# A graph layer's segment sums: 145 slot tiles a bucket in place of 150, a ring of four one-hot batches, and ScalarE's squares issued one batch ahead

## The chip, the cores and the metric

One core of a Trainium2 chip runs the whole program. The metric is the device time of one execution in microseconds; each time is given as the median of several executions.

## The reference

The program applies a layer norm and a relu to 12,500 nodes of 16 features, runs two message-passing layers over 412,500 edges, and adds the result to the input. Cut to what matters here:

```python
w = relu(edge_attr @ w1 + b1) @ w2 + b2          # per edge, E x 320
x = node_attr[dst]                               # gather
msg_s = einsum('ei,eij->ej', x, wa) * inv        # layer 1: 16 scalars ...
msg_v = einsum('ei,eij,ec->ejc', x, wb, sh1)     # ... and 4 vectors of 3
out = segment_sum(msg, src, N) / max(count, 1)   # layer 1: 28 columns and a count
...                                              # batch norm over the nodes
msg = (path_a + path_b) / sqrt(20)               # layer 2: 16 columns
node1 = segment_sum(msg, src, N) / max(count, 1) # then batch norm, x + node1
```

The change concerns the two `segment_sum`s.

## The kernel before

After a preparation (about 0.9 ms), each layer has a first and a second phase. The **first phase** walks over 403 steps of 1,024 edges, computes the messages, sorts each half step by receiving bucket, and sends the sorted messages by an indirect DMA to a table `mail` in HBM. There are 25 buckets of 500 nodes (`IN_BUCKET`). A bucket owns `ROOM` = 3840 rows of `mail`, and each row has five slots (`SLOTS`), one message each. A message is kept as three bf16 parts (85 columns with the count in layer 1, 48 in layer 2), with two columns that give its node's number in the bucket.

The **second phase** sums a bucket. Its 3840 rows are 30 rows on each of 128 partitions, so 150 "slot tiles" of 128 messages. For each tile a 128x500 bf16 one-hot matrix `spread_hot` says which node of the bucket each message belongs to, and one matmul adds `mail_in[tile].T @ spread_hot[tile]` into PSUM (`tally_ps`). The work of a bucket is cut twice:

- into 6 chunks of 5 rows (25 tiles): one DMA from `mail` to `mail_in` (`open_mail` on SP, three buffers), and one VectorE instruction that adds the two number columns into `number` (two buffers);
- each chunk into 5 batches of 5 tiles. `spread_hot` has two batches of room. VectorE makes four one-hots of a batch (`tensor_scalar` with `is_equal`, L1746). ScalarE makes the fifth from two instructions: `Square` of ramp minus number into `off_by` (L1238), then `Relu(1 - off_by)` into `spread_hot` (L1242). TensorE (`tally`, L1453) waits for both and runs five matmuls.

A semaphore `tallied` counts finished batches; VectorE and ScalarE may write batch n once batch n-2 is tallied. After a bucket, ScalarE copies the 85x500 or 48x500 sums out of PSUM (`move_tally`, L1225), TensorE turns and joins them with 8 small matmuls (`join`, L1468), and ScalarE moves that into `total` (`move_total`, L1229); all this is done inside the next bucket's first and second chunk. Bucket 0 is written out, and buckets 1 to 24 are a loop of 12 turns with two buckets each; all engines run this loop on their own and branch at its end (L930).

All of these tiles lie in one SBUF area `arena`, so the profile names `spread_hot` and `mail_in` "arena", and `tally_ps` "weight_ps".

Of the kernel before, what the change touches and what calls it, by code (L numbers as in the profile page):

```python
# [38 lines left out]
F32 = mybir.dt.float32  # L39
BF16 = mybir.dt.bfloat16  # L40
# [3 lines left out]
ALU = mybir.AluOpType  # L44
# [3 lines left out]
P = 128  # L48
# [40 lines left out]
SLOTS = 5  # L89
# [5 lines left out]
ROOM, LEAST = 3840, 3328  # L95
# [5 lines left out]
PER_CHUNK, CHUNKS_IN = 5, 6  # L101
BATCH = 5
BATCHES = PER_CHUNK * SLOTS // BATCH
# [6 lines left out]
assert BUCKETS * BUCKET_COLS == NODE_COLS and CHUNKS * CH_GROUPS == GROUPS and ROOM == P * PER_CHUNK * CHUNKS_IN  # L110
assert BATCHES * CHUNKS_IN % 2 == 0 and CHUNKS_IN % 3 == 0 and BUCKETS % 2 == 1

# [600 lines left out]
def edge_layer(nc, a, dram, keep, total, layer):  # L713
# [18 lines left out]
    with ExitStack() as ctx:  # L732
        def sb(name, shape, dt):
            return ctx.enter_context(nc.sbuf_tensor(f"{name}_{layer}", shape, dt))
# [27 lines left out]
        mail_in = carve(2560, 3 * PER_CHUNK * SLOTS * RC, BF16).rearrange("p (o s k) -> p o s k", o=3, k=RC)  # L762
# [22 lines left out]
        number = sb("number", [P, 2, PER_CHUNK * SLOTS], F32)  # L785
        off_by = sb("off_by", [P, 2, IN_BUCKET], BF16)
# [147 lines left out]
        def both_ways(eng, by_mail, one_by_one):  # L934
# [9 lines left out]
        spread_hot = one_hot[:].rearrange("p c t k -> p (c t k)")[:, 0:2 * BATCH * IN_BUCKET].rearrange(  # L944
            "p (o s k) -> p o s k", o=2, k=IN_BUCKET)
        settled_ps = comb_ps[0:NODE_PARTS, 0:BUCKET_COLS * W].rearrange("p (c k) -> p c k", k=W)

        with nc.Block() as block:
            @block.sync
            def _(sp):  # L950
# [58 lines left out]
                def open_mail(b, odd):  # L1009
                    for k in range(CHUNKS_IN):  # L1010
                        after(sp, tallied, (b * CHUNKS_IN + k - 2) * BATCHES)
                        sp.sem_inc(gate, 1)
                        sp.dma_start(
                            mail_in[:, k % 3, :, :].rearrange("p s k -> p (s k)"),
                            mail[bass.ds(b * ROOM, ROOM), :].rearrange("(p r) k -> p r k", p=P)[
                                :, k * PER_CHUNK:(k + 1) * PER_CHUNK, :].rearrange("p r k -> p (r k)")
                        ).then_inc(opened[k % 3], 16)
# [142 lines left out]
            def _(act):  # L1160
# [16 lines left out]
                def by_mail():  # L1177
# [54 lines left out]
                    def spread_last(b, odd, k, i):  # L1232
                        m = k * BATCHES + i
                        n = b * CHUNKS_IN * BATCHES + m
                        at = (i + 1) * BATCH - 1
# [6 lines left out]
                        nc.scalar.activation(spread_hot[:, m % 2, BATCH - 1, :], off_by[:, m % 2, :], ACT.Relu,  # L1242
                                             bias=1.0, scale=-1.0).then_inc(spread_by_act, 1)

                    def settle(b, odd):
                        for k in range(CHUNKS_IN):
                            for i in range(BATCHES):
                                spread_last(b, odd, k, i)
                                if not (isinstance(b, int) and b == 0):
                                    if k == 0 and i == 0:  # L1250
                                        move_tally(b - 1, 1 - odd)
                                    if k == 1 and i == 0:
                                        move_total(b - 1)
# [75 lines left out]
            def _(pe):  # L1329
# [23 lines left out]
                def by_mail():  # L1353
# [90 lines left out]
                    def tally(b, odd):  # L1444
                        after(pe, tally_out, b - 1)
                        for k in range(CHUNKS_IN):
                            for i in range(BATCHES):
                                m = k * BATCHES + i
# [3 lines left out]
                                for j in range(BATCH):  # L1452
                                    mm = nc.tensor.matmul(tally_ps[0:PARTS, odd, 0:IN_BUCKET],  # L1453
                                                          mail_in[:, k % 3, i * BATCH + j, 0:PARTS],
                                                          spread_hot[:, m % 2, j, :],
                                                          start=(m == 0 and j == 0),
                                                          stop=(m == CHUNKS_IN * BATCHES - 1 and j == BATCH - 1))
# [76 lines left out]
            def _(dve):  # L1534
# [51 lines left out]
                def by_mail():  # L1586
# [146 lines left out]
                    def count_mail(b, odd):  # L1733
                        for k in range(CHUNKS_IN):
                            n = b * CHUNKS_IN + k
                            dve.wait_ge(opened[k % 3], (b * (CHUNKS_IN // 3) + k // 3 + 1) * 16)
                            after(dve, tallied, (n - 1) * BATCHES)
                            after(dve, spread_by_act, (n - 1) * BATCHES)
                            nc.vector.tensor_tensor(number[:, k % 2, :], mail_in[:, k % 3, :, PARTS],  # L1739
                                                    mail_in[:, k % 3, :, PARTS + 1], ALU.add).then_inc(numbered, 1)  # L1740
                            dve.wait_ge(numbered, n + 1)
                            for i in range(BATCHES):
                                m = k * BATCHES + i
                                after(dve, tallied, b * CHUNKS_IN * BATCHES + m - 1)
                                for j in range(BATCH - 1):
                                    ins = nc.vector.tensor_scalar(  # L1746
                                        spread_hot[:, m % 2, j, :], ramp[:, 0:IN_BUCKET],
                                        number[:, k % 2, i * BATCH + j:i * BATCH + j + 1], None, ALU.is_equal)
                                ins.then_inc(spread, 1)
# [401 lines left out]
```

## Time and profile before

| | us |
|---|---|
| median of 3 executions | 8155.0 (8152.99 to 8168.82) |
| the profiled execution | 8165.01, of which span 8163.0 |
| second phase of layer 1 | about 3217 to 4293 |
| second phase of layer 2 | about 7066 to 8129 |

PE is TensorE (PEld its weight loads), DVE VectorE, ACT ScalarE, POOL GpSimd, SP SyncE. A line of the profile such as "x8" merges several instructions; its second number is then the time from the first one's start to the last one's end.

### The profile page before, as it was taken

Reading aid. Unit: us, or ns where it says so; the run is one execution under the profiler, and the core shown is the slowest. Engines: PE = TensorE matmul, PEld = TensorE weight load, DVE = VectorE, ACT = ScalarE, POOL = GpSimd, SP = SyncE. Lnnn points to the kernel's source line nnn. Section 1 sums busy time; section 2 is a strip of 40 time slices with the busy share of each in tenths; the row PEclk is TensorE's granted clock in tenths of the full one; section 3 lists DMA queues with packets and bytes.
Section 4 is the critical chain, followed back from the end, with each engine's and each line's share of the span. In section 5 each row is a group of like instructions: output and inputs, shape, how many; then the busy total and the mean of one; then the engine's idle time right before and its main releaser. Section 6 shows DMA issues by size and latency. Waiting matters only on the chain. (4 is left out here: it accounts for less than half of the span.)

```text
span 8163.0 us, 317467 instructions
## 1 busy us (share of the span) xinstructions
PE 6957.1 (85%) x97278; PEld 4415.8 (54%) x97278; DVE 7239.0 (89%) x22202; ACT 3929.2 (48%) x9204; POOL 1773.2 (22%) x2436
## 2 busy tenths in 40 slices
PE   1783888888888888888885999999999999888887
PEld 1311666666666665333333777777777777533332
DVE  7798999999999998787886999999999999887887
ACT  0000444444444445888881333333333333588887
POOL 0000333333333332000001333333333333200000
PEclk9999999999999999999997999999999999999999
DMA  4003555555555554222223666666666666411111
GB/s 169 2 1 138 181 186 186 186 185 181 186 187 186 186 187 159 78 80 78 78 78 115 196 196 196 196 195 196 196 196 196 196 196 196 128 46 45 46 46 43
DMA packets 633610, 1166.14 MB, mean 143 GB/s; under 512 B 312398, under 2 KB 315821, under 8 KB 632394
## 3 DMA queue, kind: packets, MB, share of 16 engines
q1 hardware_dynamic: 568205, 1020.74, 41.1%
q0 software_dynamic: 64480, 142.48, 4.9%
q14 instruction: 165, 1.35, 0.1%
q10 hardware_dynamic: 720, 0.92, 0.0%
q8 instruction: 40, 0.66, 0.0%
HBM read 729.13 MB, written 434.15 MB: 143 GB/s over the span
## 5 line engine op out<-in xcount | busy, mean ns | idle before, releaser
L1088 POOL DMA_INDIRECT mail<-arena,dest_idx x1612 | 1595.8, 990 | 3367.8 <-ACT arena L1206 3334.8
L1453 PE MATMUL weight_ps<-arena 128*85 128x500 bf16 (+1 forms) x7500 | 1865.4, 381 | 251.2 <-ACT arena L1242 160.0
L1746 DVE TENSOR_SCALAR arena<-ramp,number 128x500 bf16<-128x500 f16 x6000 | 1691.4, 347 | 385.2 <-PE weight_ps L1453 294.2
L1422 PE MATMUL sort_ps<-parts,arena 128*128 128x100 bf16 x32240 | 1727.5, 207 | 340.2 <-DVE arena L1704 298.3
L1422 PEld LDWEIGHTS sort_ps<-parts,arena 128*128 128x128 bf16 x32240 | 1537.1, 96 | 508.0 <-issue 474.1
L1704 DVE TENSOR_SCALAR arena<-ramp,pos 128x640 bf16<-128x640 f16 x4836 | 1585.5, 391 | 0.0
L1672 DVE TENSOR_TENSOR arena<-weight_ps,factor 128x240 f32<-128x240 f32 (+1 forms) x3224 | 1322.7, 441 | 215.1 <-DVE factor L1575 186.0
L1453 PEld LDWEIGHTS weight_ps<-arena 128*85 128x85 bf16 (+1 forms) x7500 | 733.9, 112 | 1361.0 <-issue 919.8
L1405 PE MATMUL weight_ps<-arena,hidden 64*128 64x120 f32 (+1 forms) x12896 | 1334.8, 319 | 95.9 <-DVE arena L1672 60.2
L1181 ACT ACTIVATE hidden<-hid_ps,b_sb 128x512 f32<-128x512 f32 x806 | 553.8, 687 | 1783.4 <-PE hid_ps L1336 1783.4
L1205 ACT COPY dest_idx<-dest 128x1 uint32 (+1 forms) x1612 | 308.7, 192 | 1921.7 <-PE sort_ps L1422 1839.9
L1680 DVE TENSOR_REDUCE parts<-arena 128x80 f32<-128x480 f32 (+1 forms) x1612 | 1180.3, 732 | 27.7
L1405 PEld LDWEIGHTS weight_ps<-arena,hidden 64*128 64x128 f32 x12896 | 975.2, 186 | 263.7 <-issue 145.1
L1238 ACT ACTIVATE off_by<-ramp,number 128x500 bf16<-128x500 f16 x1500 | 1050.3, 700 | 119.1 <-DVE number L1739 81.8
L1242 ACT ACTIVATE arena<-off_by 128x500 bf16<-128x500 bf16 x1500 | 929.7, 620 | 88.3 <-PE weight_ps L1453 22.2
L1336 PE MATMUL hid_ps<-attr,w_sb 64*64 64x512 f32 x3224 | 876.0, 620 | 0.0
L1206 ACT CAST arena<-sort_ps 128x440 bf16<-128x440 f32 (+1 forms) x1612 | 708.1, 439 | 0.0
L1390 PE MATMUL key_ps<-slot_nodes,key_w 128*64 128x24 bf16 x29016 | 601.3, 181 | 6.1 <-DMA key_w<-turned_parts 4.1
L1390 PEld LDWEIGHTS key_ps<-slot_nodes,key_w 128*64 128x64 bf16 x29016 | 525.2, 113 | 72.9 <-issue 7.3
L1940 POOL MEMSET ones_n<- 125x128 f32 x2 | 0.4, 206 | 2161.0 <-POOLq L2093 2161.0
L1197 ACT COPY arena<-key_ps 128x480 f32<-128x480 f32 (+1 forms) x806 | 420.2, 521 | 96.7 <-PE key_ps L1390 19.7
L1363 PEld LDWEIGHTS comb_ps<-at_slot,window 128*96 128x96 bf16 x806 | 96.4, 120 | 668.3 <-issue 668.3
(218 smaller groups left out, 4281.6 us busy)
## 6 DMA issues: line engine op xcount, KB each, us to landing
hots<-arena SPq DMA_DIRECT2D x403, 640.0 KB
arena<-hots SPq DMA_DIRECT2D x403, 640.0 KB
attr<-in_attr SPq DMA_DIRECT2D x1612, 96.0 KB
place_row<-place_rows SPq DMA_DIRECT2D x403, 256.0 KB
arena<-mail SPq DMA_DIRECT2D x150, 550.0 KB, 3.6
arena<-mail SPq DMA_DIRECT2D x150, 312.5 KB, 2.9
mail<-arena,dest_idx POOLq DMA_INDIRECT x1612, 3.9
window<-node SPq DMA_DIRECT2D x403, 33.0 KB
```

Source lines behind the costliest of these rows:

```text
L1088: nc.gpsimd.indirect_dma_start(mail[:, :], bass.IndirectOffsetOnAxis(dest_idx[:, 2 * s.odd + c:2 * s.odd + c + 1], 0), box[:, 2 * s.odd + ...
L1238: nc.scalar.activation(off_by[:, m % 2, :], ramp[:, 0:IN_BUCKET], ACT.Square, bias=number[:, k % 2, at:at + 1], scale=-1.0).then_inc(sprea ...
L1242: nc.scalar.activation(spread_hot[:, m % 2, BATCH - 1, :], off_by[:, m % 2, :], ACT.Relu, bias=1.0, scale=-1.0).then_inc(spread_by_act, 1)
L1336: mm = nc.tensor.matmul(hid_ps[lo:lo + HID, :], w1[lo:lo + HID, :], attr[lo:lo + HID, s.odd, :], start=True, stop=True)
L1390: mm = nc.tensor.matmul(key_ps[HID * h:HID * h + HID, o * PAIRS * NEAR:(o + 1) * PAIRS * NEAR], key_w2[:, o, :], slot_nodes[:, s.odd, h * ...
L1405: mm = nc.tensor.matmul(edge_ps[:, j % 2, h, :], hidden[rows_of, s.odd, j * P:(j + 1) * P], node_key[rows_of, s.odd, j, :], start=True, st ...
L1422: mm = nc.tensor.matmul(sort_ps[:, k * SORTED:(k + 1) * SORTED], one_hot[:, c * (1 + s.odd), t, k * P:(k + 1) * P], upper[:, s.odd, c * PA ...
L1453: mm = nc.tensor.matmul(tally_ps[0:PARTS, odd, 0:IN_BUCKET], mail_in[:, k % 3, i * BATCH + j, 0:PARTS], spread_hot[:, m % 2, j, :], start= ...
L1672: nc.vector.tensor_tensor(keyed[:, j // 2, :, j % 2, :, :], edge_ps[:, j % 2, :, :].rearrange("p h (o c) -> p h o c", c=CW), by_tile.unsqu ...
L1680: nc.vector.reduce_sum(parts[:, s.odd, :, 0:OUT].rearrange("p (h g j) o -> p h g j o", h=2, g=2)[:, :, g, :, :], keyed[:, g, :, :, :, :], ...
L1704: ins = nc.vector.tensor_scalar(one_hot[:, c * (1 + s.odd), t, :], ramp[:], s.cols(pos, c * PAIRS + t, 1), None, ALU.is_equal)
L1746: ins = nc.vector.tensor_scalar(spread_hot[:, m % 2, j, :], ramp[:, 0:IN_BUCKET], number[:, k % 2, i * BATCH + j:i * BATCH + j + 1], None, ...
```

## The change

`ROOM` falls from 3840 to 3712 rows, 29 a partition, in chunks of 5, 5, 5, 5, 5 and 4 rows: 145 tiles. A five-row chunk is now four batches of 6, 6, 6 and 7 tiles, the last chunk four of 5, so a bucket has 24 batches in place of 30. `spread_hot` holds four batches, `number` and `off_by` three buffers each. In each batch ScalarE still makes the last one-hot, and VectorE the rest: 24 and 121 a bucket (before: 30 and 120). ScalarE issues the square of batch m+1 ahead of the relu of batch m, within a bucket. `mail_in` moves in the arena to make room, and the zeroed tail of each bucket in `mail` shrinks from 512 to 384 rows.

```diff
-ROOM, LEAST = 3840, 3328
+ROOM, LEAST = 3712, 3328
-PER_CHUNK, CHUNKS_IN = 5, 6
-BATCH = 5
-BATCHES = PER_CHUNK * SLOTS // BATCH
+CHUNK_ROWS = (5, 5, 5, 5, 5, 4)
+PER_CHUNK, CHUNKS_IN = CHUNK_ROWS[0], len(CHUNK_ROWS)
+IN_BATCHES = {5: (6, 6, 6, 7), 4: (5, 5, 5, 5)}
+BATCHES, BATCH = 4, 7
+SPREADS = 4
...
-                    def spread_last(b, odd, k, i):
+                    def square_last(b, k, m, at):
                         after(act, numbered, b * CHUNKS_IN + k + 1)
-                        after(act, spread_by_act, n - 1)
-                        nc.scalar.activation(off_by[:, m % 2, :], ramp[:, 0:IN_BUCKET], ACT.Square,
-                                             bias=number[:, k % 2, at:at + 1], scale=-1.0).then_inc(spread_square, 1)
+                        after(act, spread_by_act, n - 2)
+                        nc.scalar.activation(off_by[:, m % 3, :], ramp[:, 0:IN_BUCKET], ACT.Square,
+                                             bias=number[:, k % 3, at:at + 1], scale=-1.0).then_inc(spread_square, 1)
+                    def spread_last(b, m, count):
                         after(act, spread_square, n + 1)
-                        after(act, tallied, n - 1)
+                        after(act, tallied, n - SPREADS + 1)
...
+                        for at, (k, m, first_of, count) in enumerate(every):
+                            if m == 0:
+                                square_last(b, k, m, first_of + count - 1)
+                            if m + 1 < len(every):
+                                next_k, next_m, next_first, next_count = every[at + 1]
+                                square_last(b, next_k, next_m, next_first + next_count - 1)
+                            spread_last(b, m, count)
+                            if not (isinstance(b, int) and b == 0):
+                                if m == 1:
+                                    move_tally(b - 1, 1 - odd)
+                                if m == BATCHES:
+                                    move_total(b - 1)
...
-                            after(dve, tallied, (n - 1) * BATCHES)
-                            after(dve, spread_by_act, (n - 1) * BATCHES)
+                            after(dve, spread_by_act, (n - 2) * BATCHES)
...
-                                after(dve, tallied, b * CHUNKS_IN * BATCHES + m - 1)
-                                for j in range(BATCH - 1):
+                                after(dve, tallied, b * CHUNKS_IN * BATCHES + m - SPREADS + 1)
+                                for j in range(count - 1):
```

VectorE's program in the loop, at the head of a chunk, before (each row is an instruction in program order; "x3" stands for three alike, "waits" names semaphores):

```order
L1746 TENSOR_SCALAR arena<-ramp,number 128x500 x3
L1739 TENSOR_TENSOR number<-arena 128x25 [waits spread_by_act_1,tallied_1,opened1_1]
L1741 REGISTER_ALU
L117 REGISTER_ALU [waits numbered_1]
L1746 TENSOR_SCALAR arena<-ramp,number 128x500 [waits tallied_1]
```

and now:

```order
L1765 TENSOR_SCALAR arena<-ramp,number 128x500 x5
L120 ISA [waits opened1_1]
L1758 TENSOR_TENSOR number<-arena 128x25 [waits spread_by_act_1]
L1761 REGISTER_ALU
L120 REGISTER_ALU [waits numbered_1]
L1765 TENSOR_SCALAR arena<-ramp,number 128x500 [waits tallied_1]
L1765 TENSOR_SCALAR arena<-ramp,number 128x500 x4
```

The batches are longer, and the wait of `number` for `tallied` is gone. ScalarE's program where the loop's turn begins, before:

```order
L1242 ACTIVATE arena<-off_by 128x500 [waits tallied_1,spread_square_1]
L930 UNCONDITIONAL_BRANCH
L930 ISA
L117 ISA [waits numbered_1]
L1238 ACTIVATE off_by<-ramp,number 128x500 [waits spread_by_act_1]
L117 REGISTER_ALU
L1242 ACTIVATE arena<-off_by 128x500 [waits tallied_1,spread_square_1]
L1225 COPY tally_sb<-weight_ps 85x500 [waits tallied_1]
```

and now:

```order
L1257 ACTIVATE arena<-off_by 128x500 [waits tallied_1,spread_square_1] x2
L936 UNCONDITIONAL_BRANCH
L936 ISA
L120 ISA [waits numbered_1]
L1250 ACTIVATE off_by<-ramp,number 128x500 [waits spread_by_act_1]
L120 REGISTER_ALU [waits numbered_1]
L1250 ACTIVATE off_by<-ramp,number 128x500 [waits spread_by_act_1]
L120 REGISTER_ALU
L120 REGISTER_ALU [waits spread_square_1]
L1257 ACTIVATE arena<-off_by 128x500 [waits tallied_1]
L1250 ACTIVATE off_by<-ramp,number 128x500 [waits spread_by_act_1,numbered_1]
```

Two squares now stand ahead of the first relu, and the last two relus of a bucket stand together. Where batch m+1 is the first of a chunk, its square waits for that chunk's `number`, and the relu of the chunk before stands behind it.

## Rows read from the trace of the kernel before

**Rows 1.** Windows: busy time by engine and instructions in both second phases, granted clock

```profile
core 0: us, PE busy (x) PEld busy (x) DVE busy (x) ACT busy (x) POOL busy (x), PEclk, DMA share, GB/s
3217.00:4293.00 1076.00, 953.41 (x3942) 421.47 (x3942) 862.85 (x3150) 951.15 (x1549) 0.00 (x0) 0.97 0.26 78
7066.00:8129.00 1063.00, 948.77 (x3942) 357.85 (x3942) 863.80 (x3150) 950.27 (x1549) 0.00 (x0) 0.98 0.17 45
```

**Rows 2.** Line L1225, the tally copy, one a bucket, in parts of both layers

```profile
L1225 ACT COPY tally_sb<-weight_ps x9: 552/552/553, 3432.9 to 3778.1; 85x500 f32<-85x500 f32 x9
L1225 ACT COPY tally_sb<-weight_ps x10: 551/552/552, 7405.0 to 7789.5; 48x500 f32<-48x500 f32 x10
```

**Rows 3.** Waits in layer 1's second phase: total us, times, longest

```profile
DVE arena L1746 <- PE weight_ps L1453: 169.6, 309, 5.8
PE weight_ps L1453 <- ACT arena L1242: 89.7, 139, 10.6
ACT off_by L1238 <- DVE number L1739: 29.6, 102, 8.2
ACT off_by L1238 <- issue: 23.9, 11, 2.3
ACT arena L1242 <- issue: 20.2, 11, 2.5
```

**Rows 4.** Timeline, steady state: start, us, engine, instructions [idle before]

```profile
3619.57 0.20 DVE L1739 TENSOR_TENSOR number<-arena 128x25 f32<-128x25 bf16 x1
3619.90 2.30 DVE L1746 TENSOR_SCALAR arena<-ramp,number 128x500 bf16<-128x500 f16 x8
...
3626.35 0.71 ACT L1238 ACTIVATE off_by<-ramp,number 128x500 bf16<-128x500 f16 x1 [0.17 <-DVE number L1739]
3627.10 0.62 ACT L1242 ACTIVATE arena<-off_by 128x500 bf16<-128x500 bf16 x1
3627.62 0.70 ACT L1238 ACTIVATE off_by<-ramp,number 128x500 bf16<-128x500 f16 x1
3627.82 6.30 PE L1453 MATMUL weight_ps<-arena 128*85 128x500 bf16 x25 [0.24 <-ACT arena L1242]
3628.35 0.62 ACT L1242 ACTIVATE arena<-off_by 128x500 bf16<-128x500 bf16 x1
...
3629.08 2.38 DVE L1746 TENSOR_SCALAR arena<-ramp,number 128x500 bf16<-128x500 f16 x8 [0.33 <-PE weight_ps L1453]
...
3632.90 0.71 ACT L1238 ACTIVATE off_by<-ramp,number 128x500 bf16<-128x500 f16 x1 [0.17 <-DVE number L1739]
```

**Rows 5.** Timeline: two batches without a pause on PE, then TensorE's join

```profile
3611.19 2.28 PE L1453 MATMUL weight_ps<-arena 128*85 128x500 bf16 x10 [0.26 <-DVE arena L1746]
...
3613.31 0.95 PE L1468 MATMUL comb_ps<-gather_parts,tally_sb 85*125 85x29 f32 x8
...
3614.40 0.26 ACT L1229 COPY total<-comb_ps 125x116 f32 x1 [0.79 <-PE comb_ps L1468]
```

**Rows 6.** Whole trace, lines L1746, L1238, L1242: ns min/median/max

```profile
L1746 DVE TENSOR_SCALAR arena<-ramp,number x6000: 339/346/354, 3217.2 to 8126.7; 128x500 bf16<-128x500 f16 x194
L1238 ACT ACTIVATE off_by<-ramp,number x1500: 694/696/715, 3217.2 to 8125.6; 128x500 bf16<-128x500 f16 x188
L1242 ACT ACTIVATE arena<-off_by x1500: 619/620/622, 3217.9 to 8126.4; 128x500 bf16<-128x500 bf16 x188
```

**Rows 7.** Timeline of ACT and PE, the loop's turn in layer 1

```profile
3600.67 0.62 ACT L1242 ACTIVATE arena<-off_by 128x500 bf16<-128x500 bf16 x1
3603.33 0.71 ACT L1238 ACTIVATE off_by<-ramp,number 128x500 bf16<-128x500 f16 x1 [2.04 <-issue]
3605.19 0.62 ACT L1242 ACTIVATE arena<-off_by 128x500 bf16<-128x500 bf16 x1 [1.15 <-issue]
...
3605.91 5.02 PE L1453 MATMUL weight_ps<-arena 128*85 128x500 bf16 x15 [3.23 <-ACT arena L1242]
```

**Rows 8.** Timeline of DVE, the loop's turn in layer 2

```profile
7613.90 1.13 DVE L1746 TENSOR_SCALAR arena<-ramp,number 128x500 bf16<-128x500 f16 x4
7617.28 0.21 DVE L1739 TENSOR_TENSOR number<-arena 128x25 f32<-128x25 bf16 x1 [2.25 <-PE weight_ps L1453]
7617.62 2.17 DVE L1746 TENSOR_SCALAR arena<-ramp,number 128x500 bf16<-128x500 f16 x8
```

**Rows 9.** Windows around the turn of Rows 7

```profile
3602.70:3606.00 3.30, 0.09 (x1) 0.12 (x2) 1.13 (x4) 1.52 (x3) 0.00 (x0) 1.00 0.57 173
3606.00:3609.00 3.00, 3.00 (x9) 1.29 (x9) 1.05 (x4) 2.94 (x6) 0.00 (x0) 0.53 0.01 3
```

**Rows 10.** Line L1013, the loads of `mail_in`: issue to landing

```profile
L1013 SPq DMA_DIRECT2D arena<-mail  x300: 327/333/650, 3212.9 to 8109.0; - x150
...
DMA to landing us min/median/max: 2.7/3.5/5.8
```

More of the change, by code:

```diff
@@ L109 @@
 MAIL_ROWS = BUCKETS * ROOM + 4 * P
-assert BUCKETS * BUCKET_COLS == NODE_COLS and CHUNKS * CH_GROUPS == GROUPS and ROOM == P * PER_CHUNK * CHUNKS_IN
-assert BATCHES * CHUNKS_IN % 2 == 0 and CHUNKS_IN % 3 == 0 and BUCKETS % 2 == 1
+assert BUCKETS * BUCKET_COLS == NODE_COLS and CHUNKS * CH_GROUPS == GROUPS and ROOM == P * sum(CHUNK_ROWS)
+assert BATCHES * CHUNKS_IN % SPREADS == 0 and BATCHES * CHUNKS_IN % 3 == 0 and CHUNKS_IN % 3 == 0 and BUCKETS % 2 == 1
+assert all(len(b) == BATCHES and sum(b) == r * SLOTS for r, b in IN_BATCHES.items())
 def after(eng, sem, value):
@@ L784, in edge_layer @@
         ramp = sb("ramp", [P, SLOTS * P], F16)
-        number = sb("number", [P, 2, PER_CHUNK * SLOTS], F32)
-        off_by = sb("off_by", [P, 2, IN_BUCKET], BF16)
+        number = sb("number", [P, 3, PER_CHUNK * SLOTS], F32)
+        off_by = sb("off_by", [P, 3, IN_BUCKET], BF16)
         tally_sb = sb("tally_sb", [PARTS, 2, IN_BUCKET], F32)
@@ L943, in edge_layer, with batches @@
         tally_ps = weight_ps[:, 0, :, :]
-        spread_hot = one_hot[:].rearrange("p c t k -> p (c t k)")[:, 0:2 * BATCH * IN_BUCKET].rearrange(
-            "p (o s k) -> p o s k", o=2, k=IN_BUCKET)
+        def batches(k):
+            first_of, out = 0, []
+            for count in IN_BATCHES[CHUNK_ROWS[k]]:
+                out.append((k * BATCHES + len(out), first_of, count))
+                first_of += count
+            return out
         settled_ps = comb_ps[0:NODE_PARTS, 0:BUCKET_COLS * W].rearrange("p (c k) -> p c k", k=W)
@@ L1240, in spread_last @@
+                    def spread_last(b, m, count):
+                        n = b * CHUNKS_IN * BATCHES + m
                         after(act, spread_square, n + 1)
[L1241 to L1242 removed]
+                        after(act, tallied, n - SPREADS + 1)
+                        nc.scalar.activation(spread_hot[:, m % SPREADS, count - 1, :], off_by[:, m % 3, :], ACT.Relu,
@@ L1243, in spread_last @@
                                              bias=1.0, scale=-1.0).then_inc(spread_by_act, 1)
                     def settle(b, odd):
[L1246 to L1253, printed above, removed]
+                        every = [(k, *of) for k in range(CHUNKS_IN) for of in batches(k)]
@@ L1446, in tally @@
                         for k in range(CHUNKS_IN):
-                            for i in range(BATCHES):
-                                m = k * BATCHES + i
+                            for m, first_of, count in batches(k):
                                 after(pe, spread, b * CHUNKS_IN * BATCHES + m + 1)
@@ L1451, in tally @@
                                 pe.sem_inc(gate, 1)
-                                for j in range(BATCH):
+                                for j in range(count):
                                     mm = nc.tensor.matmul(tally_ps[0:PARTS, odd, 0:IN_BUCKET],
-                                                          mail_in[:, k % 3, i * BATCH + j, 0:PARTS],
-                                                          spread_hot[:, m % 2, j, :],
+                                                          mail_in[:, k % 3, first_of + j, 0:PARTS],
+                                                          spread_hot[:, m % SPREADS, j, :],
                                                           start=(m == 0 and j == 0),
-                                                          stop=(m == CHUNKS_IN * BATCHES - 1 and j == BATCH - 1))
+                                                          stop=(m == CHUNKS_IN * BATCHES - 1 and j == count - 1))
                                 mm.then_inc(tallied, 1)
```

25 lines of the change are left out of this document (14 added, 11 removed).

## The prediction

> **What bounds the kernel now.** I read the windows of the two second phases first: 1076 and 1063 us, together 2139 of the 8165 us of the profiled execution [rows 1]. The change touches nothing else that takes time, so this is the whole stake. TensorE is busy 953 us of layer 1's 1076, ScalarE 951, VectorE 863, so no busy share names the bound. The waits do. VectorE waits 170 us for TensorE, TensorE waits 90 us for ScalarE's relu (L1242), and ScalarE's own idle time is short and goes to VectorE's `number` and to "issue" [rows 3]. The chain ends at ScalarE.
>
> The timeline shows its pace. Square to relu takes 0.73 to 0.75 us start to start (3627.62 to 3628.35), because the relu reads the square's result; relu to square takes 0.52 (3627.10 to 3627.62), the time for which the relu really holds the engine. So one batch costs 1.25 us, while TensorE starts 25 matmuls in 6.30 us, one batch each 1.26, where it could run faster. At the chunk's end the square waits for the new `number`, and the whole chunk takes 3632.90 - 3626.35 = 6.55 us [rows 4]. Six chunks are 39.3, the copies of tally and total about 1.5: 40.8 us a bucket. The tally copies stand 345.2 / 8 = 43.15 us apart in layer 1 and 384.5 / 9 = 42.72 in layer 2 [rows 2]; the rest, 4.7 and 3.8 us per turn of the loop (two buckets), is lost at the turn. In layer 1 ScalarE stands there with nothing to wait for, 23.9 / 11 = 2.2 us before a square and 20.2 / 11 = 1.8 before a relu [rows 3]; one such turn is in [rows 7]. In layer 2 VectorE is the late one: from the last one-hot's start (7613.90 + 3 x 0.26) to `number` at 7617.28 is 2.6 us in place of 0.26 [rows 8]. TensorE's pause is followed by a stretch at a granted clock of 0.53, so most of it at the lower of its two levels, 1.2 GHz [rows 9].
>
> **The change, part by part.** A bucket must be priced on each engine.
>
> *VectorE.* Eight one-hots without a pause take 2.17 us, so the pitch is (2.17 - 0.346) / 7 = 0.26 us, also across a batch boundary whose wait is already met [rows 6, 8]. 121 of them are 31.5 us. `number` puts 0.33 us ahead of each chunk's first one-hot (3619.57 to 3619.90) [rows 4]: 6 x 0.33 = 2.0. Sum 33.5 us a bucket.
>
> *TensorE.* Ten matmuls over a batch boundary take 2.28 us: (2.28 - 0.375) / 9 = 0.212 us each. 145 are 30.7, the join 0.95 [rows 5]: 31.7 us, five tiles or 1.1 us fewer than before, though that does not count unless TensorE paces.
>
> *ScalarE.* 24 pairs in place of 30. How closely two independent instructions follow each other is shown for relu to square (0.52), not for square to relu without the dependence. The bounds are 0.52 and today's 0.73, so a pair is 1.04 to 1.25 us and 24 are 25.0 to 30.0, with the two copies (0.55 and 0.26) [rows 2, 5] 25.8 to 30.8 us. I take 28, nearer the middle, as the square itself lasts 76 ns longer than the relu [rows 6]. At either end it is below VectorE's 33.5. The Trainium skill (ScalarE: Activation LUTs, What ACT_TABLE_LOAD costs) gives an ACTIVATE with a pointer bias 280 ns + 0.833 ns per element and lets back-to-back ones overlap by 93 ns; by that a square would hold the engine 0.60 us and 24 pairs and the copies would be 27.9 us, the sum for the bucket unchanged. The trace agrees with the duration (696 ns); no row shows the overlap for a square.
>
> So VectorE becomes the pace, if the ring of four lets the others lag behind it. The place to test is the chunk boundary. Let T be the start of a chunk's `number`. The previous chunk's last relu now stands behind the new chunk's first square, which waits for this `number`: square at T + 0.3, relu at about T + 0.9, done at T + 1.5, matmuls from T + 1.65 (0.10 from a relu's end at 3627.72 to TensorE's start in [rows 4], some more for the waits), the last of seven started 1.27 later, and `tallied` seen 0.4 after that (the batch begun at 3627.82 started its last matmul 0.86 later, and VectorE went on at 3629.08 [rows 4]): T + 3.3. VectorE needs that buffer again for the fourth batch of the new chunk, at T + 0.33 + 15 x 0.26 = T + 4.2. So the lag is hidden with 0.9 us to spare in each of the five such boundaries. With a ring of two it would not be. ScalarE has then 5.8 us for four pairs of 1.25 at most, and TensorE 25 x 0.212 = 5.3 for VectorE's 21 x 0.26 + 0.33 = 5.8, so both catch up. `move_tally` makes ScalarE wait for the last batch of the old bucket, but the next relu is then needed 2.6 us (two batches) later and takes 0.55 + 0.6 + 0.62. `move_total` waits for the join behind the first chunk, and uses up the 0.9; I add 0.3 us a bucket for it.
>
> The loads: chunk n's load starts when chunk n-3 is tallied, at T + 3.3 of chunk n-2, so 2 x 5.8 - 3.3 = 8.3 us before `number` wants it. It lands after 3.5, at most 5.8 us [rows 10]. Cost nothing; without that cover it would be up to 3.5 us a chunk.
>
> *The loop's turn.* In layer 1 ScalarE loses 2.2 + 1.8 = 4.0 us and it reaches the branch about when VectorE is in the last chunk, so it is some 1.5 us late plus 1.8: TensorE gets its first relus about 3 us late, 0.9 are covered, and some of the rest is caught up; 2 us reach VectorE. In layer 2 VectorE's own 2.3 us are lost whole, since it is now the pace. A slow-clock stretch of 3 us costs TensorE about 1.5, of which its spare 1.8 us a bucket takes most; I add 0.7. So 2.7 to 3 us a turn in either layer; between nothing and the 4.3 of today.
>
> *Smaller room.* 128 rows fewer a bucket hold zeros only if the mail fits. Counting from the edge list the rows that each bucket fills (for each half step the bucket's edges divided by five, rounded up, summed), I get 3559 to 3680, so all are below 3712 and above 3328: the same path is taken. The shorter zero tails are small DMAs in the preparation, next to other work: nothing.
>
> Sum for a turn: 2 x 33.5 + 2 x 0.3 + 2.8 = 70.4, so 35.2 us a bucket. 50 buckets are 1760 us against 2139: 379 less. The profiled execution would be 8165 - 379 = 7786; it is 10 above the median of 8155, so the median goes to about **7776**.
>
> **The rivals.**
>
> *The turn is as dear as today.* Today 4.3 us a turn are lost (mean of 4.7 and 3.8). If nothing of it is hidden and the slow clock then leaves TensorE 1.5 us behind: 67.6 + 4.3 + 1.0 = 72.9 a turn, 1822 in all, 7838. For it: the engines that stand still are not in the hands of the ring. The Trainium skill (Runtime: NRT & Kernel Launch, Instruction fetch mechanics) says that a taken branch whose target is outside the two pages at hand waits for a fetch; by that rule each engine's pause stays, which is this rival. Against: today the pauses in one layer sit on ScalarE, which now has slack.
>
> *The turn is free.* The loop's programs are shorter, the pauses move or are covered: 33.8 x 50 = 1690, 7706.
>
> *The chunk boundary shows.* If the relu behind the new square comes 1.6 us later than I place it, 0.7 us of each of five boundaries reaches VectorE: 50 x 5 x 0.7 = 175 more, about 7950. For it: the relu in that place waits for two engines one after the other. Against: 0.9 us to spare.
>
> *Slower than before.* VectorE's pitch rises to its full instruction time, 0.346 us, when it, ScalarE and TensorE use SBUF without pauses: 121 x 0.346 + 2.0 + 1.7 = 45.6 a bucket, 2280 in all, 8296. It decides from a pitch of (42.8 - 3.7) / 121 = 0.323 us on. Against it: the eight at 0.26 ran while TensorE and ScalarE worked [rows 4, 8]. The Trainium skill (SBUF — State Buffer, Who interferes with whom) has only VectorE and GpSimd share a port; GpSimd is idle here (x0) [rows 1].
>
> *It does not do what it says.* Were a bucket over 3712 rows, the other, edge-by-edge path would run and be far slower; the count excludes it but for an error of mine.
>
> **How the numbers follow.** Forecast (VectorE paces, part of the turn shows) 0.68, with its own range 7735 to 7815; dear turn 0.11; free turn 0.08; chunk boundary 0.09; slower 0.03; no change 0.01. The range reaches to the dear and the free turn: 7705 to 7850. A measurement of this kernel tells about 0.2% from no change, so faster by more than that 0.95, the same 0.015, slower 0.035.
>
> **What would show it.** Right: VectorE idle before L1765 for `tallied` only near the turn; its windows over 90% busy by pitch, with tally copies 34.5 to 36 us apart; TensorE waiting for VectorE or ScalarE in small pieces; square to relu at 0.52 to 0.65 where both are ready. Wrong: VectorE waiting for TensorE in every chunk (boundary, or TensorE the pace), a pitch above 0.26, waits of `number` for DMA, or copies more than 37 us apart.

## The result and the profile after

| | before | after |
|---|---|---|
| median of 4 executions, us | 8158.8 (8152.99 to 8168.82) | 7675.19 (7672.73 to 7678.46) |
| ratio | | 0.9406 [0.939, 0.9423] |
| profiled execution, of which span | 8165.01, 8163.0 | 7677.33, 7675.4 |
| second phases, from the first `number` to the last tally copy | 2138.0 | 1674.2 |
| between them (layer 2's first phase) | 2773.5 | 2750.1 |

The kernel is 5.9% faster. Of the 488 us between the two profiled executions 464 were saved in the second phases, where 379 were forecast, and 23 in layer 2's first phase, in which no computation is changed. The predicted 7776 us (7705 to 7850) is 101 us above the measured 7675, and the measured time lies below the range.

The windows of the two second phases, which answer to [rows 1]:

```profile
core 0: us, PE busy (x) PEld busy (x) DVE busy (x) ACT busy (x) POOL busy (x), PEclk, DMA share, GB/s
3217.00:4053.00 836.00, 803.29 (x3816) 444.09 (x3817) 815.01 (x3174) 696.18 (x1248) 0.00 (x0) 1.00 0.33 97
6804.00:7641.00 837.00, 808.45 (x3817) 383.55 (x3817) 815.54 (x3174) 694.89 (x1248) 0.00 (x0) 1.00 0.20 55
```

VectorE, at 80 and 81% before, is now busy 97% of both stretches. ScalarE fell from 88 and 89% to 83%, and the granted clock rose from 0.97 and 0.98 to 1.00. The tally copies (L1239 now) in most of layer 1's loop, for [rows 2]; the columns are the count, the duration in ns (min/median/max), and the first and last start in us:

```profile
L1239 ACT COPY tally_sb<-weight_ps x21: 548/552/557, 3320.1 to 3987.4; 85x500 f32<-85x500 f32 x21
```

667.3 / 20 = 33.37 us a bucket; before it was 43.15. The waits of layer 1's second phase, for [rows 3] (total us, times, longest):

```profile
ACT off_by L1250 <- DVE number L1758: 105.1, 100, 8.1
PEld weight_ps L1472 <- issue: 90.3, 132, 11.1
ACT total L1243 <- PE comb_ps L1487: 38.7, 24, 1.8
PE weight_ps L1472 <- issue: 30.3, 73, 0.6
PE weight_ps L1472 <- ACT arena L1257: 10.9, 1, 10.9
```

No row has VectorE waiting. Its 170 us for TensorE are gone, and so are the two rows of ScalarE's "issue". ScalarE waits for VectorE's `number`, as a follower does. The steady state on VectorE and ScalarE, for [rows 4] (start, us, engine, instructions, [idle before]):

```profile
3500.73 0.20 DVE L1758 TENSOR_TENSOR number<-arena 128x25 f32<-128x25 bf16 x1
3501.06 5.55 DVE L1765 TENSOR_SCALAR arena<-ramp,number 128x500 bf16<-128x500 f16 x21
3506.52 0.20 DVE L1758 TENSOR_TENSOR number<-arena 128x25 f32<-128x25 bf16 x1
...
3500.97 0.71 ACT L1250 ACTIVATE off_by<-ramp,number 128x500 bf16<-128x500 f16 x1 [0.65 <-DVE number L1758]
3501.59 0.60 ACT L1257 ACTIVATE arena<-off_by 128x500 bf16<-128x500 bf16 x1
3502.09 0.70 ACT L1250 ACTIVATE off_by<-ramp,number 128x500 bf16<-128x500 f16 x1
3502.70 0.60 ACT L1257 ACTIVATE arena<-off_by 128x500 bf16<-128x500 bf16 x1
3503.21 0.69 ACT L1250 ACTIVATE off_by<-ramp,number 128x500 bf16<-128x500 f16 x1
```

21 one-hots follow each other 0.26 us apart, through four batches, without a stop. Square to relu takes 0.61 us and relu to square 0.51, so a pair is 1.11, not the 1.25 of before. Behind the chunk's `number` (T = 3500.73) the new square starts at T + 0.24 and the old chunk's relu at T + 0.86.

And the turn of the loop, for [rows 7] and [rows 8]; VectorE's branch lies at 3515.6:

```profile
3512.61 4.24 DVE L1765 TENSOR_SCALAR arena<-ramp,number 128x500 bf16<-128x500 f16 x16
3516.76 0.20 DVE L1758 TENSOR_TENSOR number<-arena 128x25 f32<-128x25 bf16 x1
...
3515.36 0.60 ACT L1257 ACTIVATE arena<-off_by 128x500 bf16<-128x500 bf16 x1
3515.87 0.70 ACT L1250 ACTIVATE off_by<-ramp,number 128x500 bf16<-128x500 f16 x1
3516.48 1.11 ACT L1257 ACTIVATE arena<-off_by 128x500 bf16<-128x500 bf16 x2
3517.50 1.30 ACT L1250 ACTIVATE off_by<-ramp,number 128x500 bf16<-128x500 f16 x2
...
3513.84 9.70 PE L1472 MATMUL weight_ps<-arena 128*85 128x500 bf16 x45 [0.31 <-issue]
```

At this turn no engine stops as it did before: 16 one-hots and the step to `number` take 4.15 us over the branch, 0.26 each; ScalarE goes from its last two relus straight to two squares; TensorE runs 45 matmuls through it. The windows around it, for [rows 9], show the clock at its upper level, 2.4 GHz, where before it stood near the lower one:

```profile
3514.00:3520.00 6.00, 6.00 (x30) 3.35 (x29) 5.87 (x24) 6.00 (x12) 0.00 (x0) 1.00 0.31 94
```

One more view tells the two kernels apart: the DMA queues over most of layer 1's loop (packets, MB, share of the 16 engines), first before, then after.

```profile
q1 hardware_dynamic: 19440, 76.04, 26.3%
q14 instruction: 56, 0.46, 0.2%
q8 instruction: 1, 0.02, 0.0%
```

```profile
q1 hardware_dynamic: 19008, 71.87, 33.3%
q8 instruction: 1, 0.02, 0.0%
```

Queue q14 carries instructions. Before, it moved 56 packets of 8 KB in this stretch, five a turn; now none. In these two kernels the pause at the turn goes together with the packets; whether one causes the other is the question of the second group of experiments.

### The profile page after: what moved, and what is told of

The parts are those of the page before. It is cut to its first block and busy times, and to the rows that moved or that the text cites. A ratio compares the mean times of both kernels' runs of the same rounds, so it can differ in the third digit from the quotient of the medians.

```text
span 7675.4 us, 314405 instructions
## 1 busy us (share of the span) xinstructions
PE 6666.9 (87%) x97028; PEld 4458.7 (58%) x97028; DVE 7142.9 (93%) x22252; ACT 3424.3 (45%) x8604; POOL 1806.3 (24%) x2436
## 5 line engine op out<-in xcount | busy, mean ns | idle before, releaser
L1102 POOL DMA_INDIRECT mail<-arena,dest_idx x1612 | 1628.8, 1010 | 3311.7 <-ACT arena L1220 3276.7
L1472 PE MATMUL weight_ps<-arena 128*85 128x500 bf16 (+1 forms) x7250 | 1575.5, 374 | 77.5 <-issue 57.0
L1765 DVE TENSOR_SCALAR arena<-ramp,number 128x500 bf16<-128x500 f16 x6050 | 1597.2, 344 | 37.4
L1472 PEld LDWEIGHTS weight_ps<-arena 128*85 128x85 bf16 (+1 forms) x7250 | 782.2, 111 | 849.0 <-issue 179.0
L1250 ACT ACTIVATE off_by<-ramp,number 128x500 bf16<-128x500 f16 x1200 | 836.1, 701 | 213.0 <-DVE number L1758 212.9
L1257 ACT ACTIVATE arena<-off_by 128x500 bf16<-128x500 bf16 x1200 | 720.3, 604 | 0.0
```

The source lines that it names most:

```text
L1102: nc.gpsimd.indirect_dma_start(mail[:, :], bass.IndirectOffsetOnAxis(dest_idx[:, 2 * s.odd + c:2 * s.odd + c + 1], 0), box[:, 2 * s.odd + ...
L1250: nc.scalar.activation(off_by[:, m % 3, :], ramp[:, 0:IN_BUCKET], ACT.Square, bias=number[:, k % 3, at:at + 1], scale=-1.0).then_inc(sprea ...
L1257: nc.scalar.activation(spread_hot[:, m % SPREADS, count - 1, :], off_by[:, m % 3, :], ACT.Relu, bias=1.0, scale=-1.0).then_inc(spread_by_a ...
L1472: mm = nc.tensor.matmul(tally_ps[0:PARTS, odd, 0:IN_BUCKET], mail_in[:, k % 3, first_of + j, 0:PARTS], spread_hot[:, m % SPREADS, j, :], s ...
L1765: ins = nc.vector.tensor_scalar(spread_hot[:, m % SPREADS, j, :], ramp[:, 0:IN_BUCKET], number[:, k % 3, first_of + j:first_of + j + 1], N ...
```

## The experiments

Each kernel ran beside the one before on the same chip, whose median there was 8161 to 8189 us; so ratios are compared. A run's name in the text is its number (e1, e2, ...).

### Where the gain comes from

**e1_150_tiles** undoes the smaller room alone.

```diff
-ROOM, LEAST = 3712, 3328
+ROOM, LEAST = 3840, 3328
-CHUNK_ROWS = (5, 5, 5, 5, 5, 4)
+CHUNK_ROWS = (5, 5, 5, 5, 5, 5)
```

> The changed kernel with 3840 rows a bucket and six chunks of five rows: 150 tiles, all else (ring of four, squares ahead) as in the change. It tells what the five tiles were worth. Theory: VectorE paces, five more one-hots of 0.26 us a bucket, 1.3 x 50 = 65 us more than the change, 7740, and no pause at the loop's turn. Rival 1: the missing pause depends on the loop's length in instructions; a few more bring it back, 4 us x 24 turns, 7800 or more. Rival 2: the 22 us that layer 2's first phase gained come from the smaller mail table; then they go back too, 7762.

Measured 0.9491 [0.9475, 0.9507]. In layer 1 a bucket takes (4077.7 - 3315.0) / 22 = 34.67 us:

```profile
L1239 ACT COPY tally_sb<-weight_ps x23: 548/552/555, 3315.0 to 4077.7; 85x500 f32<-85x500 f32 x23
```

That is 1.30 more than 33.37, exactly five one-hots of 0.26. In layer 2 a turn costs 0.7 us more, and there q14 shows 54 packets against 2 in layer 1's loop. The five tiles are worth 65 us through VectorE, and in layer 2 a pause came back although nothing was done to the loop but to lengthen it.

**e2_ring_two** and **e9_ring_three** keep everything but the ring: `SPREADS = 2`, and `SPREADS = 3`.

> The changed kernel with two batches of spread_hot in place of four, all else as in the change. Theory: the last relu of a chunk stands behind the next chunk's number, the matmuls of that batch come some 3 us after it, and with two buffers VectorE stands about 1.8 us at each of five chunk ends: 42 us a bucket, about 8120. Rival: the gain is in the order of ScalarE's instructions and the tile count, the ring matters little: below 7750.

> The changed kernel with three batches of spread_hot in place of four. Theory: the chunk's last batch is tallied about 3.3 us after number starts; with three buffers VectorE wants that room at 2.9 us, so it waits 0.4 us at each of five chunk ends, and more behind the join: 33.4 + 2.0 + 0.5 a bucket, about 7800. Rival: the lag is shorter than worked out and three are enough: 7680.

Measured 1.0148 [1.0131, 1.0165] for two, with 45.5 us a bucket where 42 were expected, and 0.9593 [0.9577, 0.9609] for three, with 36.3 to 36.6 where 35.9 were. The waits in 700 us of layer 1, for two and for three:

```profile
ACT off_by L1250 <- DVE number L1758: 208.4, 89, 8.2
DVE arena L1765 <- PE weight_ps L1472: 164.4, 177, 2.3
PE weight_ps L1472 <- ACT arena L1257: 135.3, 79, 11.1
```

```profile
ACT off_by L1250 <- DVE number L1758: 130.1, 109, 8.2
DVE arena L1765 <- PE weight_ps L1472: 43.8, 108, 0.8
```

The bigger batches and the early square need the ring: with two buffers VectorE waits for TensorE, TensorE for ScalarE and ScalarE for VectorE, and the kernel is slower than before. Neither loop moves instruction packets at its turns, so this is the ring's own price. With three, VectorE's waits are 0.4 us each; with four there are none.

**e3_square_at_relu** puts each square back directly ahead of its relu.

```diff
-                            if m == 0:
-                                square_last(b, k, m, first_of + count - 1)
-                            if m + 1 < len(every):
-                                next_k, next_m, next_first, next_count = every[at + 1]
-                                square_last(b, next_k, next_m, next_first + next_count - 1)
+                            square_last(b, k, m, first_of + count - 1)
                             spread_last(b, m, count)
```

> The changed kernel with each square directly ahead of its own relu, as before the change; ring of four and 145 tiles kept. Theory: ScalarE needs 24 x 1.25 + 0.8 = 30.8 us a bucket, below VectorE's 33.4, so nothing changes: 7675 within 10 us. Rival: ScalarE's copies and its waits for number make it the pace: 34.5 us a bucket or more, 7730 or more.

Measured 0.941 [0.9393, 0.9427], the same as the change. A pair is 1.26 us again on ScalarE's timeline, but 24 pairs of it are 30.2 us, below VectorE's 33.4:

```profile
3562.46 0.69 ACT L1250 ACTIVATE off_by<-ramp,number 128x500 bf16<-128x500 f16 x1
3563.19 0.62 ACT L1257 ACTIVATE arena<-off_by 128x500 bf16<-128x500 bf16 x1
3563.71 0.70 ACT L1250 ACTIVATE off_by<-ramp,number 128x500 bf16<-128x500 f16 x1
```

**e4_only_145**, **e12_ring_alone** and **e13_ring_and_order** come from the other side: the batches of five and old order with 145 tiles and a ring of two (e4), with 150 tiles and a ring of five (e12), and the latter with the squares ahead (e13). e13's edit against the change:

```diff
-ROOM, LEAST = 3712, 3328
+ROOM, LEAST = 3840, 3328
-CHUNK_ROWS = (5, 5, 5, 5, 5, 4)
+CHUNK_ROWS = (5, 5, 5, 5, 5, 5)
-IN_BATCHES = {5: (6, 6, 6, 7), 4: (5, 5, 5, 5)}
-BATCHES, BATCH = 4, 7
-SPREADS = 4
+IN_BATCHES = {5: (5, 5, 5, 5, 5)}
+BATCHES, BATCH = 5, 5
+SPREADS = 5
```

> The kernel before with 145 tiles alone: ring of two, square at its relu, five batches a chunk (of five tiles, in the last chunk of four). number and off_by keep their three buffers. Theory: ScalarE still needs 30 pairs of 1.25 us, so the tiles alone are worth nearly nothing: 8140 to 8160 but for the loop's turn. Rival: the work falls with the tiles, 5 of 150 of 2139 us: 8085.

> The ring alone: 150 tiles, batches of five with one of five on ScalarE, each square directly ahead of its relu, as before, but five batches of spread_hot in place of two and three of number and off_by. Theory: ScalarE paces with 30 x 1.25 + 0.8 = 38.4 us a bucket and its pauses at the turn where its loop lies badly, 39 to 40.5 us: 0.98 of before. Rival: the ring is what counts whatever ScalarE does: below 36 us a bucket, 0.95.

> As the run with the ring alone, but with each square one batch ahead of its relu. Theory: a pair takes 1.11 us, 30 of them and the copies 34.1 us, VectorE needs 120 x 0.26 + 2.0 = 33.2; with the pauses of ScalarE's loop 34.5 to 36 us a bucket, 0.955 of before. Rival: the order is worth nothing here either, as in the run with the square at its relu: as the ring alone.

| | ratio | us a bucket, layer 2 | instruction packets at layer 2's turns |
|---|---|---|---|
| e4: 145 tiles alone | 0.993 [0.9914, 0.9947] | 40.6 | no |
| e12: ring alone | 0.9815 [0.9799, 0.9832] | 39.6 | yes |
| e13: ring and order | 0.9551 [0.9535, 0.9567] | 35.4 | yes |
| e1: ring, order, 24 batches | 0.9491 [0.9475, 0.9507] | 35.1 | yes |
| the change | 0.9406 [0.939, 0.9423] | 33.4 | no |

With 30 pairs a bucket ScalarE is the pace, 30 x 1.26 = 37.8 us and the copies, so the ring alone gives little and the order of the squares 4.2 us a bucket. With 24 pairs the same order gives nothing (e3). Larger batches and early squares are two ways to take ScalarE off the path. The larger batches do it alone (e3). The early squares nearly do: e13 lacks the larger batches and stays 0.4 us a bucket behind e1, as 30 x 1.11 us and the copies are 34.1, still above VectorE's 33.2.

The gain of e4 isn't the tiles'. Its layer 1 loop has the packets and the old pace; in layer 2 they are absent and a bucket takes (7919.0 - 7107.3) / 20 = 40.59 us, where the kernel before has 42.7 with a pause and 40.9 without one (e10, below). The queue is layer 1's, the copies are layer 2's:

```profile
q14 instruction: 57, 0.47, 0.2%
```

```profile
L1239 ACT COPY tally_sb<-weight_ps x21: 551/552/554, 7107.3 to 7919.0; 48x500 f32<-48x500 f32 x21
```

### Whose pause it is at the turn

**e7_sbuf_before** gives the kernel before the three buffers of `number` and `off_by`, unused, to see whether other addresses explain the 23 us in layer 2's first phase.

```diff
-        number = sb("number", [P, 2, PER_CHUNK * SLOTS], F32)
-        off_by = sb("off_by", [P, 2, IN_BUCKET], BF16)
+        number = sb("number", [P, 3, PER_CHUNK * SLOTS], F32)
+        off_by = sb("off_by", [P, 3, IN_BUCKET], BF16)
```

> The kernel before with number and off_by allocated for three buffers, of which two are used: only what lies behind them in SBUF moves. Theory: layer 2's first phase, 13.17 us per two steps before and 13.05 in every variant of the change so far, gets its 22 us from this shift: 8133 where before takes 8155, the second phases unchanged. Rival: it comes from elsewhere (the place of mail_in, the instruction streams): 8155.

Measured 0.9998 [0.9989, 1.0008]: these two buffers don't. The change moved `mail_in` too and made `mail` smaller. But e4 has `mail_in` within 60 words of its old place, e1 and e12 have the old 3840 rows, and all three take 13.05 us for two steps of that phase, as the change does. So none of these explains it alone.

**e5_after_moved** puts idle instructions ahead of VectorE's bucket loops in the changed kernel, executed once, which move the loops in VectorE's program.

```diff
+                    for _ in range(80 if first else 206):
+                        dve.sem_inc(gate, 1)
                     every_bucket(dve, count_mail)
```

> The changed kernel with semaphore instructions that nobody waits for ahead of VectorE's second-phase loop, 80 in layer 1 and 206 more in layer 2. They only move the loop in VectorE's instruction stream. Theory: the pause at the loop's turn depends on where the loop lies against fixed blocks of instructions that are fetched whole; VectorE's 330 instructions now lie over three blocks in place of two, so a fetch and a pause of about 2.3 us come back at each turn, 24 x 2.3 = 55 us, and some us for the added instructions: 7740 on the chip where the change takes 7675. Rival: the pause went because the loops became shorter; moving them changes nothing but the added instructions, 7690.

Measured 0.9479 [0.946, 0.9497]. VectorE now stands at each turn, waiting for nothing the profile shows. The instruction packets are back. Below are two turns on its timeline, the copies, and queue q14, all of layer 1:

```profile
3546.82 0.20 DVE L1758 TENSOR_TENSOR number<-arena 128x25 f32<-128x25 bf16 x1 [1.94 <-issue]
3615.45 0.20 DVE L1758 TENSOR_TENSOR number<-arena 128x25 f32<-128x25 bf16 x1 [1.80 <-issue]
```

```profile
L1239 ACT COPY tally_sb<-weight_ps x22: 547/550/556, 3343.7 to 4066.0; 85x500 f32<-85x500 f32 x22
```

```profile
q14 instruction: 55, 0.45, 0.2%
```

722.3 / 21 = 34.40 us a bucket, so a turn costs 2 x (34.40 - 33.37) = 2.1 us. The second phases together take 1718.9 us, 45 more than the change; the stretch between them, in which the 206 idle instructions run, takes 14 more. Nothing else differs inside the loop. So the pause follows the place of the loop's instructions.

**e6_before_moved** and **e10_before_placed** do the reverse in the kernel before. e6 has 60 idle instructions on ScalarE ahead of layer 1's loop and 80 on VectorE ahead of layer 2's. e10 adds 196 on ScalarE ahead of layer 2's loop, and divides VectorE's 80: 20 stand behind its loop of layer 1, and so ahead of layer 2's step loop, and 60 ahead of its bucket loop. The edit of e10:

```diff
+                    for _ in range(60 if first else 196):
+                        act.sem_inc(gate, 1)
                     every_bucket(act, settle)
...
+                    for _ in range(0 if first else 60):
+                        dve.sem_inc(gate, 1)
                     every_bucket(dve, count_mail)
+                    for _ in range(20 if first else 0):
+                        dve.sem_inc(gate, 1)
```

> The kernel before with such instructions ahead of two loops: 60 ahead of ScalarE's in layer 1, 80 ahead of VectorE's in layer 2. Theory: both loops then lie over two blocks, no fetches and no pause at the turn in either layer, the clock stays up, and every bucket takes 40.8 us: 2040 in place of 2138, so 8060 where before takes 8155. Rival: the loops of 320 and 350 instructions are too long wherever they lie: 8155.

> The kernel before with idle semaphore instructions that place its loops: 60 and 196 ahead of ScalarE's second-phase loops, 60 ahead of VectorE's in layer 2, and 20 on VectorE between the layers. Theory: no pause at any turn, so both second phases run at 40.8 us a bucket, 98 us less than before; and layer 2's step loop, whose turn is 0.12 us longer on VectorE in before than in the changed kernel, falls from 13.17 to 13.05 us (22 us). With some 8 us for the added instructions 0.986 of before. Rival: the 0.12 us has another cause, and 13.17 stays: 0.989.

e6 came to 0.993 [0.991, 0.995]. Layer 1's turns lost their pause (40.8 us for odd and even buckets). In layer 2 VectorE no longer comes late to `number`, but ScalarE, whose second loop the 60 had moved as well, now stood at the turn, and q14 shows 58 packets:

```profile
7582.74 0.71 ACT L1238 ACTIVATE off_by<-ramp,number 128x500 bf16<-128x500 f16 x1 [2.06 <-issue]
```

```profile
q14 instruction: 58, 0.48, 0.2%
```

e10 came to 0.9847 [0.9831, 0.9863]: 1.5% off the old kernel by instructions that do nothing. Its copies are 897.5 / 22 = 40.80 us apart in layer 1 and 899.1 / 22 = 40.87 in layer 2, and its 403 `at_place` instructions of layer 2's first phase run from 4349.7 to 6948.8, 2599 us where the kernel before takes 2642 and the change 2620:

```profile
L1225 ACT COPY tally_sb<-weight_ps x23: 552/554/556, 3309.8 to 4207.3; 85x500 f32<-85x500 f32 x23
L1225 ACT COPY tally_sb<-weight_ps x23: 551/553/554, 7065.9 to 7965.0; 48x500 f32<-48x500 f32 x23
```

```profile
L1650 DVE TENSOR_SCALAR at_place<-place_row,by_part x403: 468/482/486, 4349.7 to 6948.8; 128x1024 bf16<-128x1024 bf16 x135
```

So e10 is the kernel before without its pauses, and it tells how the gain divides. Its second phases take 2051.7 us together, 86 less than the 2138.0 before; the change takes 1674.2, another 378 less. Of the 464 us that the second phases gained, 86 are the price of badly placed loops, which the change escaped by chance, and 378 belong to the ring, the larger batches and the fewer tiles.

In layer 2 ScalarE's loop stands 60 instructions further in e6 and 256 further in e10. It pauses in the first and not in the second, just as with no shift. That fits a fixed grid of 256 instructions. The Trainium skill (Runtime: NRT & Kernel Launch, Instruction fetch mechanics) gives such a grid: pages of 256 instructions, two of them at hand, and a fetch when a branch leads outside. VectorE's loop of some 330 instructions and ScalarE's of 260 (before 350 and 320, counted in the program) can lie on two pages or on three. The trace agrees as far as it goes: packets of 8 KB and a pause in some places, neither in others. That the grid has 256 places is argued from these two shifts alone; no run scans it.

Packets don't always cost time. e12 moves them in layer 2 as well, and VectorE stands in some turns, but there ScalarE is the pace and the buckets stay 832.3 / 21 = 39.63 us apart, odd and even alike:

```profile
q14 instruction: 54, 0.44, 0.2%
```

```profile
DVE number L1754 <- issue: 7.0, 3, 2.4
```

```profile
L1239 ACT COPY tally_sb<-weight_ps x22: 551/552/553, 7108.4 to 7940.7; 48x500 f32<-48x500 f32 x22
```

### A version with more on ScalarE

**e11_more_on_act** uses ScalarE's idle time: in three batches a bucket it makes two one-hots, so 27, and VectorE 118.

```diff
+TWO_OF = (0, 2, 4)
+OWN = tuple(2 if i == BATCHES - 1 and k in TWO_OF else 1 for k in range(CHUNKS_IN) for i in range(BATCHES))
...
-                                for j in range(count - 1):
+                                for j in range(count - OWN[m]):
```

**e14_more_act_placed** is e11 with 60 idle instructions on ScalarE ahead of layer 1's loop. **e15_and_steps_placed** adds to e14 20 on VectorE between the layers and 100 ahead of its second bucket loop.

> The changed kernel with three more one-hots a bucket made by ScalarE (two of the seven in the last batch of the first, third and fifth chunk): 118 on VectorE, 27 on ScalarE. Theory: VectorE paces at 118 x 0.26 + 2.0 = 32.6 us a bucket, ScalarE needs 27 x 1.11 + 0.8 = 30.8, TensorE 31.7: 39 us less than the change, 7636 where the change takes 7675. Rival: TensorE or ScalarE behind the chunk ends is already so near that it paces: 7675 or more.

> The kernel that gives ScalarE 27 one-hots a bucket (VectorE 118), with 60 idle instructions on ScalarE ahead of layer 1's second phase, which move its loops in both layers. Theory (ScalarE's longer loop was only badly placed): no instruction packets in the loops of the second phases, ScalarE's stand of about 3 us at the turn gone, and VectorE paces at 33.37 - 3 x 0.26 = 32.6 us a bucket, some 1635 us for both phases, ratio about 0.936. Rival (with three more one-hots on ScalarE another wait costs something in each bucket too): the turn's pause goes, but 33.0 to 33.3 us a bucket stay, ratio 0.938 to 0.941, no better than the change. Rival (no placement): ratio 0.9495 as without them.

> The same kernel, and 20 idle instructions on VectorE between the layers, which move its step loop of layer 2, and 100 behind that loop, which keep its bucket loop clear. Theory: two steps of layer 2 take 12.96 us in place of 13.05, about 18 us less over 197 turns, some 3 to 5 us of it given back by the 120 idle instructions: ratio about 0.934. Rival (the step of 12.96 us seen before belongs to something else): 13.05 us, and a time 3 to 6 us longer than without these.

e11 came to 0.9495 [0.9479, 0.9511], slower than the change. Its turn in layer 1, on ScalarE:

```profile
3520.06 1.12 ACT L1260 ACTIVATE arena<-off_by 128x500 bf16<-128x500 bf16 x2
3524.21 1.31 ACT L1254 ACTIVATE off_by<-ramp,number 128x500 bf16<-128x500 f16 x2 [3.03 <-issue]
```

The same place in e14, its copies, and its waits:

```profile
3530.39 1.12 ACT L1260 ACTIVATE arena<-off_by 128x500 bf16<-128x500 bf16 x2
3531.41 1.30 ACT L1254 ACTIVATE off_by<-ramp,number 128x500 bf16<-128x500 f16 x2
```

```profile
L1243 ACT COPY tally_sb<-weight_ps x22: 548/554/562, 3336.0 to 4029.9; 85x500 f32<-85x500 f32 x22
```

```profile
DVE arena L1771 <- PE weight_ps L1477: 4.5, 22, 0.2
```

The 60 instructions took the 3 us away: 0.9395 [0.938, 0.9411]. A bucket takes 693.9 / 21 = 33.04 us, 0.33 less than the change and not the 0.78 that three one-hots would give; VectorE now waits briefly for TensorE again, 0.2 us a bucket, so TensorE's bound may be near; what takes the other 0.25 us is not shown. Both second phases take 1662.1 us, 12 less than the change; in the ratios that can't be told from 0.9406. e15 came to 0.9399 [0.9377, 0.942], and two steps of layer 2 took 13.05 us as in the change: the 20 instructions that had helped the old kernel did nothing here.

## Why the prediction missed

**VectorE as the pace** was right, and nearly exact: one-hots 0.26 us apart and 0.30 to 0.33 us ahead of each chunk's first, 33.37 us a bucket for the 33.5 of the sum.

**TensorE and ScalarE below it** was right. ScalarE's pair, taken at about 1.13 between 1.04 and 1.25, is 1.11. With the overlap of 93 ns that the Trainium skill gives (ScalarE: Activation LUTs, What ACT_TABLE_LOAD costs), the prediction's estimate for a square was 0.60 us. The trace agrees: 0.61.

**The chunk boundary** was right: the relu came at T + 0.86 (predicted T + 0.9), and VectorE never waited. e9 bears out the timing: the prediction's times put the room free at T + 3.3, a ring of three wants it at T + 2.9, and VectorE's waits there are 0.4 us each.

**Smaller room** took the same path, and its five tiles are worth 1.30 us a bucket (e1).

**The loop's turn** is the step that failed. I carried over the pauses of the kernel before, ScalarE's 4.0 us and VectorE's 2.3, and let 2.8 us a turn through. Measured: none of it, as odd and even buckets take the same 33.4 us. The working treated the pause as a property of the branch; the runs show that it depends on where the loop lies (e5, e6, e10). My own rival "the turn is free" gave 7706 and a chance of 0.08 for this ("the pauses move or are covered"). That the new loops lay well was luck: nothing in the change aims at it. The price was well read: had VectorE's loop lain badly, 2.1 us a turn would have come (e5) in place of 2.3. What could not be read from the busy rows was whether it would. The rival "the turn is as dear" took the fetch rule of the Trainium skill (Runtime: NRT & Kernel Launch, Instruction fetch mechanics) to keep each pause. Applied to the loops' new places, the same rule allows them to vanish, as they did here. The views needed were the queue of instruction packets by stretch and each loop's length and place in its engine's program.

**The 0.3 us for `move_total`** was not needed either: no wait of VectorE stands there.

**The 379 us** forecast for the second phases come close to the 378 by which the change beats the kernel before without pauses, but they are not the same quantity: the forecast counts some 37 us for shorter pauses, and puts the rest too low.

In numbers, the turn of two buckets was put at 70.4 us and took 66.7. The difference is 2.8 for the pause, 0.6 for `move_total`, 0.3 for VectorE's pace. Over both phases the forecast was 86 us too high (by chance the same figure as for the pauses above), of the 109 by which the profiled execution (7786 predicted, 7677 measured) was missed.

**"The change touches nothing else that takes time"** failed by the other 23 us: layer 2's step loop takes 13.05 us for two steps and not 13.17, with the difference at its turn on VectorE. The buffers of `number` and `off_by` are excluded (e7). Idle instructions ahead of it moved it to 12.96 in the old kernel (e10). They were VectorE's 20: in e6 ScalarE's 60 alone stand ahead of this loop, and it keeps its 13.17. So the place of code acts here too, but the same 20 did nothing in e15. That the change's 23 us come from this is likely and not shown; which place is good for this loop stays open.

## What to carry to other kernels

Before pricing a change of a loop's body, look at the instruction queue in that stretch. If packets come with every turn, the loop may lie badly on one engine; whether that costs anything depends on whether the engine has slack. The pause can leave or arrive with an edit ahead of the loop or in it, so give both cases a real chance, 2 us a turn apart here. When a measured gain or loss has the size of such a pause, shift the loop by some idle instructions before believing in another cause.

## What the runs showed of the hardware

- Idle instructions, executed once, changed the time by -1.5% (e10) and +0.8% (e5), and the gap between e11 and e14, 1.1%, is made by 60 of them.
- In the kernel before, TensorE stopped for 2.5 to 4.8 us at each of the turns, and each stop was followed by a stretch near the lower clock, such as the 0.53 of [rows 9]. Without these stops the clock is 1.00 in both second phases of the change.
- An engine can stand twice at one turn: ScalarE in the kernel before [rows 7], 2.0 and then 1.2 us.
